# Another order of loads and calls, and head variances summed over 33 elements, in a fused cross-attention and FFN kernel

**Profiler page.** How to read it: one execution, slowest core, us unless ns; L and a number is a source line. 1 busy time by engine, 2 the same in 40 slices (tenths; PEclk the granted TensorE clock), 3 DMA queues, 4 the chain that set the end, 5 groups by cost and what they waited for, 6 DMA issues and landing times.

```text
span 182.1 us, 3899 instructions; the slowest of 8 cores (179.9 to 182.1 us)
## 1 busy us (share of the span) xinstructions
PE 169.5 (93%) x1356; PEld 119.8 (66%) x1356; DVE 159.9 (88%) x357; ACT 155.0 (85%) x342; POOL 77.1 (42%) x54
## 2 busy tenths in 40 slices
PE   7897898799899998999999999999999999999990
PEld 7866576366666685776767776867567777666650
DVE  1589989999998999999999999987899999999941
ACT  3255158999999999999999999999999999788880
POOL 7010566799699236783762696005000002111110
PEclk9999999999999999999999999999999999999997
DMA  5898999620111305800000056610000000000033
GB/s 131 214 328 191 312 301 301 257 64 5 30 59 30 136 6 166 318 2 2 0 4 0 4 160 184 228 67 7 2 0 0 4 4 0 0 0 0 0 95 90
DMA packets 8404, 16.84 MB, mean 92 GB/s; under 512 B 2774, under 2 KB 3798, under 8 KB 8384
## 3 DMA queue, kind: packets, MB, share of 16 engines
q1 hardware_dynamic: 8380, 16.58, 29.9%
q10 hardware_dynamic: 4, 0.00, 0.0%
HBM read 15.63 MB, written 0.82 MB: 90 GB/s over the span
## 4 chain that ended last, share of the span: by engine, by line
PE 53%; DVE 20%; ACT 10%; issue 6%; DMA 4%; POOL 3%; ACTq 1%; SPq 0%; DVEq 0%
PE Z L511 12%; PE Z L690 11%; PE Z L642 7%; PE Z L635 7%; PE Z L714 4%; DMA Yf<-yT 4%; ACT Pb L1249 4%; PE Z L653 4%; ACT W L1128 3%; DVE nmax L1731 2%; DVE kvar L1713 2%; POOL kr L407 2%; DVE Kb L1721 2%; DVE Kb L1706 2%; PE Z L704 2%
## 5 line engine op out<-in xcount | busy, mean ns | idle before, releaser
L407 POOL TENSOR_TENSOR kr<-kvar,half 128x16 f32<-128x16 f32 (+1 forms) x9 | 29.1, 3237 | 15.5 <-DVE kvar L1715 15.3
L1249 ACT ACTIVATE Pb<-Z,nmax 100x345 f32<-100x345 f32 x64 | 34.9, 558 | 0.6 <-DVE nmax L1731 0.4
L1731 DVE TENSOR_REDUCE nmax<-Z 100x2 f32<-100x690 f32 x32 | 27.7, 866 | 0.0
L642 PEld LDWEIGHTS Z<-ident,Pb 100*128 100x128 f32 (+1 forms) x192 | 19.0, 147 | 7.9 <-issue 3.3
L642 PE MATMUL Z<-ident,Pb 100*128 100x100 f32 (+1 forms) x192 | 23.3, 254 | 0.2
L1263 ACT ACTIVATE PTs<-Z 128x400 f32<-128x400 f32 (+1 forms) x48 | 22.9, 515 | 0.1
L690 PE MATMUL Z<-W,XQT 128*100 128x512 fp8e4 (+1 forms) x96 | 21.7, 361 | 0.1
L635 PE MATMUL Z<-KT,QT 32*100 32x361 f32 x128 | 18.1, 499 | 0.0
L1128 ACT ACTIVATE W<-RAW,wscale 128x1408 int8<-128x1408 f32 x12 | 17.9, 1510 | 0.0
L1120 ACT ACTIVATE W<-RAW 128x1408 fp8e4<-128x1408 f32 x12 | 16.6, 1383 | 0.0
L690 PEld LDWEIGHTS Z<-W,XQT 128*100 128x100 bf16 x96 | 11.2, 124 | 6.2 <-issue 1.5
(11 more groups left out here) (201 smaller groups left out, 455.6 us busy)
## 6 DMA issues: line engine op xcount, KB each, us to landing
RAW<-w1r SPq DMA_DIRECT2D x4, 704.0 KB, 16.0
RAW<-w2r SPq DMA_DIRECT2D x4, 704.0 KB, 6.4
RAW<-w3r SPq DMA_DIRECT2D x4, 704.0 KB, 4.1
Yf<-yT SPq DMA_DIRECT2D x4, 361.0 KB, 8.1
wqf<-wq SPq DMA_DIRECT2D x2, 512.0 KB, 8.7
wof<-wo SPq DMA_DIRECT2D x1, 1024.0 KB, 11.9
XC<-x SPq DMA_DIRECT2D x4, 200.0 KB
out<-OUT SPq DMA_DIRECT2D x4, 200.0 KB
```

The costliest lines, as they stand in the source:

```text
L407: pool.tensor_tensor(dst, src, half[0:rows, 0:n], ALU.pow).then_inc(ready, 1)
L642: mm = pe.transpose(S[k][0:ROWS[c], j * S1:j * S1 + S1], Pb[0:S1, g % 2, j, c * P:c * P + ROWS[c]], ident[0:S1, 0:S1])
L1249: act.activation(Pb[0:S1, g % 2, j, :], S[k][0:S1, 0:MAIN], ACT.Exp, bias=nmax[b % 2][:, h:h + 1], accum_out=rsum[b % 2][:, h:h + 1]).then ...
L1731: dve.tensor_reduce(nmax[b % 2][:, h:h + 2], Z[0:S1, k:k + 2, 0:MAIN], X, ALU.max, negate=True).then_inc(s_max, 1)
```

**Timings so far.**

| | before |
|---|---|
| median of 3 runs | 184.62 us (183.6 to 185.75) |
| span of the profiled execution, slowest core | 182.1 us |
| spans of the 8 cores | 179.9 to 182.1 us |
| median granted TensorE clock of the two dies | 0.994 and 0.994 |
| TensorE busy | 169.5 us (93%) |
| VectorE busy | 159.9 us (88%) |
| ScalarE busy | 155.0 us (85%) |
| GpSimd busy | 77.1 us (42%) |
| DMA | 16.84 MB, mean 92 GB/s |

**Task.**

```python
def ln_head(t, w, b):            # over each head's 32 elements, EPS = 1e-6
    m, v = mean(t), var(t)
    return (t - m) * rsqrt(v + EPS) * w + b
q = ln_head((layernorm(x) @ Wq + bq).heads, qn_w, qn_b)          # x: (32, 100, 512)
k = ln_head((y_main @ Wk + bk).heads, kn_w, kn_b)                # y: (32, 361, 256)
v = (y_main @ Wv + bv).heads                                     # y_main: the first 345
k_dca, v_dca = ln_head(y_dca @ Wkd + bkd), y_dca @ Wvd + bvd     # y_dca: the last 16
ctx = softmax(q kT * 32**-0.5) v + softmax(q k_dcaT * 32**-0.5) v_dca   # 16 heads
x = x + ctx @ Wo + bo
t = layernorm(x)                 # FFN: int8-like activations, ternary weights
h = silu(bitlinear(t, w1)) * bitlinear(t, w2)                    # 1408 wide
out = x + bitlinear(h, w3)
```

**Modification.** Three things. The squares of each head, scaled by 32**-0.5 before they are squared, are written into tiles of 33 elements a head whose last element holds HEAD_EPS, so that one reduction gives variance plus epsilon; a tensor_scalar after each reduction falls away. SyncE's list of loads has another order. The lists of calls of TensorE, VectorE, ScalarE and GpSimd are reordered, with other PSUM banks and, on TensorE, more explicit waits between the calls; the calls themselves and their number of matmuls stay. The long lists are cut here to their beginnings.

```diff
         XNT = pair("XNT", [P, QC * S1], early)
         Qb = sb("Qb", [S1, QD], F32, early)
-        QF = sb("QF", [P, QD], F32, early)
+        QF = sb("QF", [P, H, HD + 1], F32, early)
         Kb = [sb(f"Kb{i}", [P, QD], F32, early) for i in range(CH)]
-        Ksq = sb("Ksq", [P, QD], F32, early)
+        Ksq = sb("Ksq", [P, H, HD + 1], F32, early)
         KDT = sb("KDT", [P, NG, DK_ROWS], F32, early)
 
         Bo = sb("Bo", [P, QD], F32, early)
...
         Wkd = sb("Wkd", [P, KC, QD], F32, setup)
-        DKsq = sb("DKsq", [DK_ROWS, QD], F32, setup)
+        DKsq = sb("DKsq", [DK_ROWS, H, HD + 1], F32, setup)
         DK = sb("DK", [DK_ROWS, QD], F32, setup)
-        sb("gap1", [P, 360], F32, setup)
+        sb("gap1", [P, 344], F32, setup)
         wvf = sb("wvf", [P, KC, QD], F32, setup)
         sb("gap2", [P, 352 + 1200], F32, setup)
         Wvd = sb("Wvd", [P, KC, QD], F32, setup)
...
@@ -330,45 +330,45 @@
 
             load_wk(0)
             load_wk(1)
+            load_w(Yd, ydT, yd_loaded)
+            load_x(0)
             load_y(0)
-            load_x(0)
             load_wq(0)
             load_wq(1)
-            load_w(Yd, ydT, yd_loaded)
             load_w(Wkd, wkd, wkd_loaded)
             load_w(wvf, wv, wv_loaded)
+            load_norms()
+            load_y(1)
             load_bq()
-            load_norms()
-            load_bv()
-            load_y(1)
+            load_w(wof, wo, wo_loaded)
             load_x(1)
-            load_w(wof, wo, wo_loaded)
+            load_x(2)
             load_w(Wvd, wvd, wvd_loaded)
-            load_bo()
-            load_x(2)
+            load_piece(1)
+            load_piece(0)
+            load_piece(2)
             load_x(3)
-            load_piece(0)
-            load_piece(1)
-            load_piece(2)
-            load_piece(3)
             load_y(2)
             place_dca_v(0)
+            load_bv()
+            load_piece(3)
             place_dca_v(1)
             place_dca_v(2)
             load_y(3)
             place_dca_v(3)
-            load_piece(4)
+            load_bo()
             place_dca_v(4)
             place_dca_v(5)
+            load_piece(6)
             place_dca_v(6)
+            load_piece(4)
+            load_piece(5)
+            load_piece(7)
             place_dca_v(7)
-            load_piece(5)
-            load_piece(6)
-            load_piece(7)
-            load_piece(8)
             load_piece(9)
             load_piece(10)
             load_piece(11)
+            load_piece(8)
             store(0)
             store(1)
             store(2)
@@ -394,6 +394,9 @@
             pool.wait_ge(const_ready, 5)
             pool.tensor_tensor(centre[:, :], ident[:, :], blocks[:, :, :].rearrange("p g d -> p (g d)"), ALU.add).then_inc(const_ready, 1)
             pool.memset(kvar[:, :, :], 1.0).then_inc(kvar_set, 1)
+            pool.memset(Ksq[:, :, HD:HD + 1], HEAD_EPS).then_inc(eps_set, 1)
+            pool.memset(QF[:, :, HD:HD + 1], HEAD_EPS).then_inc(eps_set, 1)
+            pool.memset(DKsq[:, :, HD:HD + 1], HEAD_EPS).then_inc(eps_set, 1)
             pool.memset(half[:, :], -0.5).then_inc(const_ready, 1)
 
             def clear_vb():
...
@@ -440,6 +445,7 @@
                 low(CN[1][:, :, :], by_group(CF), CN[0][:, :, :], ctx_low)
 
             def rsqrt_dca():
+                pool.wait_ge(const_ready, 7)
                 pool.wait_ge(dk_step, DK_VAR)
                 rsqrt(dr[:, :], dvar[:, :], H, DK_ROWS, dk_step)
 
@@ -458,36 +464,36 @@
             rsqrt_dca()
             x_norm(1)
             k_norm(1, 0)
-            x_norm(2)
             low_w(Wo, wof, slice(0, 2), wo_high, 1, o_ready)
             low_w(Wo, wof, slice(2, 4), wo_high, 1, o_ready)
+            low_y(2)
+            x_norm(2)
             k_norm(1, 1)
-            low_y(2)
             k_norm(1, 2)
             q_norm(1)
             low_y(3)
             x_norm(3)
             k_norm(2, 0)
+            residual(0)
+            residual(1)
             q_norm(2)
             k_norm(2, 1)
             k_norm(2, 2)
-            residual(0)
             low_ctx(0)
+            residual(2)
+            residual(3)
             k_norm(3, 0)
             k_norm(3, 1)
-            residual(1)
             k_norm(3, 2)
             q_norm(3)
             low_ctx(1)
-            residual(2)
             t_rms(0)
+            low_ctx(2)
             t_rms(1)
-            residual(3)
-            low_ctx(2)
             t_rms(2)
             low_ctx(3)
+            z_rms(0)
             t_rms(3)
-            z_rms(0)
             z_rms(1)
             z_rms(2)
             z_rms(3)
@@ -609,6 +615,9 @@
             def project_v(b, c, k):
                 if b == 0 and c == 0:
                     pe.wait_ge(v_ready, 1)
+                if c == 0:
+                    pe.wait_ge(y_high, b + 1)
+                    pe.wait_ge(y_low, b + 1)
                 project_y(b, c, k, Wv, v_done)
 
             def turn_r(b, k):
...
@@ -716,399 +725,456 @@
                     mm.then_inc(y_done, 1)
 
             pe.wait_ge(ones_set, 1)
-            warm_up(7, 8)
             pe.wait_ge(const_ready, 7)
-            turn_bias(4)
-            pe.wait_ge(b_copied, 1)
-            spread_bias(4)
-            warm_up(7, 4)
-            project_k(0, 0, 3)
-            project_k(0, 1, 0)
-            turn_x(0, 7)
-            project_k(0, 2, 2)
+            warm_up(0, 8)
+            turn_bias(1)
+            warm_up(2, 4)
+            spread_bias(0)
+            project_k(0, 0, 1)
             pe.wait_ge(bk_ready, 1)
-            project_dca_k(4)
-            project_q(0, 1)
+            turn_x(0, 0)
+            project_k(0, 1, 2)
             pe.wait_ge(k_biased, 1)
-            centre_dca_k(3)
+            project_k(0, 2, 1)
+            pe.wait_ge(k_biased, 2)
+            project_dca_k(2)
             pe.wait_ge(xt_low, 1)
-            project_v(0, 0, 7)
-            pe.wait_ge(dk_step, 2)
+            pe.wait_ge(xt_high, 1)
+            project_q(0, 0)
+            pe.wait_ge(k_biased, 3)
+            centre_dca_k(1)
+            project_v(0, 0, 2)
+            turn_k(0, 0, 3)
             project_v(0, 1, 4)
-            project_v(0, 2, 6)
-            pe.wait_ge(k_biased, 3)
-            turn_k(0, 0, 2)
-            project_k(1, 0, 5)
             pe.wait_ge(q_biased, 1)
-            project_k(1, 1, 1)
-            turn_k(0, 1, 0)
+            project_v(0, 2, 0)
+            pe.wait_ge(v_copied, 1)
+            project_k(1, 0, 2)
+            pe.wait_ge(kt_full, 1)
+            turn_k(0, 1, 3)
+            pe.wait_ge(v_copied, 2)
+            project_k(1, 1, 4)
+            pe.wait_ge(v_copied, 3)
+            turn_dca(0)
+            turn_k(0, 2, 1)
             pe.wait_ge(k_biased, 4)
-            turn_k(0, 2, 5)
-            pe.wait_ge(kt_full, 1)
             project_dca_v(2)
-            pe.wait_ge(dk_step, 7)
-            turn_dca(3)
+            pe.wait_ge(dkt_full, 1)
+            turn_x(1, 0)
             pe.wait_ge(kt_full, 2)
-            turn_q(0, 0)
+            project_v(1, 0, 3)
             pe.wait_ge(kt_full, 3)
-            turn_x(1, 5)
+            turn_q(0, 1)
+            pe.wait_ge(xt_low, 2)
+            pe.wait_ge(xt_high, 2)
+            project_k(1, 2, 0)
+            pe.wait_ge(k_biased, 5)
+            scores(0, 0, 0, 4)
+            scores(0, 0, 1, 6)
+            project_q(1, 1)
             pe.wait_ge(dv_copied, 1)
-            project_k(1, 2, 2)
-            pe.wait_ge(v_copied, 3)
-            scores(0, 0, 0, 6)
...
@@ -1145,7 +1211,7 @@
 
             def square_dca(k):
                 act.wait_ge(dk_step, DK_CENTRED)
-                act.activation(DKsq[:, :], S[k][0:DK_ROWS, :], ACT.Square).then_inc(dk_step, 1)
+                act.activation(DKsq[:, :, 0:HD], heads(S[k][0:DK_ROWS, :]), ACT.Square, scale=SCALE).then_inc(dk_step, 1)
 
             def root_k():
                 act.wait_ge(k_var, CH)
@@ -1193,17 +1259,19 @@
 
             def square_q(t):
                 act.wait_ge(q_centred, t + 1)
-                need(act, q_sum, t)
-                act.activation(QF[0:S1, :], Qb[:, :], ACT.Square).then_inc(q_squared, 1)
+                need(act, q_var, t)
+                act.activation(QF[0:S1, :, 0:HD], heads(Qb[:, :]), ACT.Square, scale=SCALE).then_inc(q_squared, 1)
 
             def square_k(b, c):
                 n = CH * b + c
                 act.wait_ge(k_biased, n + 1)
-                need(act, k_sum, n)
-                act.activation(Ksq[0:ROWS[c], :], Kb[c][0:ROWS[c], :], ACT.Square).then_inc(k_squared, 1)
+                need(act, k_var, n)
+                act.activation(Ksq[0:ROWS[c], :, 0:HD], heads(Kb[c][0:ROWS[c], :]), ACT.Square, scale=SCALE).then_inc(k_squared, 1)
 
             def affine_q(t, k):
                 act.wait_ge(qt_done, t + 1)
+                if t == 0:
+                    act.wait_ge(norm_scaled, 1)
                 need(act, s_done, 2 * NG * (t - 1))
```

(285 more changed lines are left out.)

1035 lines of the change are left out of this document (448 added, 587 removed).

**Outcome.** New time over old: 1.012, so slower.

| | before | changed |
|---|---|---|
| median of 14 runs each | 184.56 us (183.59 to 185.75) | 186.60 us (185.65 to 190.07) |
| ratio to before | | 1.012 (95% interval 1.0089 to 1.0151) |
| spans of the 8 cores, profiled execution | 179.9 to 182.1 us | 180.6 to 188.2 us |
| TensorE busy on core 6 | 168.9 us | 170.6 us |
| VectorE busy on core 6 | 158.7 us | 155.1 us |

The change makes the kernel 1.2% slower, about 2 us. The profiled execution of the changed kernel was its longest, 190.07 us, and a slow one, which the ratio leaves out.

A forecast was written before the change was run, and what follows sets the result against it. TensorE was taken to hold the kernel from about 45 us on, leaving gains only in the head: -1.7 variances, +1.0 Y, -0.8 work moved into the wait, -1 gaps, about -2.5 us, giving 182.1 us, range 179.3 to 185.2.

The forecast's parts named there:

- another 1 us of the head's gaps: In the head, where TensorE stands idle 4.87 us in all, the new order of calls closes another 1 us.
- 471 ns each, 1.5 to 2 us in the head: Head variances: VectorE's second instruction, 471 ns each, goes; some five removals lie on the chain, worth 1.5 to 2 us.
- The later Y, +1.0 us: Head loads: 264 KB now go ahead of the first Y, putting it about 1 us later.
- X statistics and key parts moved into the wait, -0.8 us: Wait for first Y: X statistics and key weights' low parts are done in it instead of after it, -0.8 us.
- The strongest way to the other side: New order makes TensorE wait in the full stretch, or later Y isn't made good: 3 us lost; 0.13 for over 1% slower.

**Why the prediction was wrong.**

The forecast was 182.1 us, faster; the kernel took 186.60 us, slower by 1.2% (1.0089 to 1.0151).

**Main cause.** The new order of calls behind about 48 us costs about 3.0 us on a core. With the sums, the old loads and the new order throughout the kernel stood at 1.011 (1.006 to 1.0159) of the time before; with only the calls behind 48 us put back into the old order it stood at 1.0006 (0.9981 to 1.003). From the fifth row maximum to the last output the two took 130.62 and 127.58 us, and five of the eight cores of the changed kernel take 130.6 to 130.7 us too (the others 131.4 to 133.4). On core 6 its fifth row maximum comes 2.25 us earlier than before (47.28 against 49.53 us), and the core still ends 1.5 us later at its last output. The rest of the balance, in ratios: the sums alone 0.9969, the new order of the head added to them 1.0006 with old loads, the new order of the rest 1.011, the new loads 1.012. Which calls of the rest cost the time was shown only in part: 1.4 us lie behind the fourth attention residual, 1.6 us stay open between 48 and 154 us.

**The step that failed: the new order of calls was counted only as "another 1 us of the head's gaps", with nothing put against it.** The gaps of TensorE in 15 to 50 us did close, by 1.3 us in the mean of the eight cores (3.4 to 2.1 us), so that half of the step was right. What failed is that the new order was given no price behind the head, where it cost 3.0 us: a full TensorE was read as a floor below which nothing could fall and above which nothing would rise. Its busy time isn't a constant of its instructions: the same 1356 matmuls kept it busy for 168.9 us before and 170.6 us after on core 6, and in 80 to 110 us it was busy 30.00 of 30.00 us before and 29.65 us after. The new order of the head, on the old loads, brought no gain in time either: 1.0006 with it against 0.9969 with the old head, with intervals that just overlap.

**"471 ns each, 1.5 to 2 us in the head": right on a typical core, over-sized for the slowest.** The sums over 33 elements alone, with loads and order as before, brought 0.3%, some 0.6 us. But over all their executions on record the median core took 179.8 us against 181.4 us, 1.6 us less. In the profiled execution four cores ended at 177.3 to 177.8 us and three at 181.4 to 181.9 us, and the slowest counts. The 471 ns themselves were the mean of eight very unequal instructions on core 7, one of which took 2.16 us, beside a subtraction on GpSimd. The timelines of VectorE and GpSimd on core 7 before:

```profile
18.62 2.16 DVE L1715 TENSOR_SCALAR kvar<-kvar 128x16 f32<-128x16 f32 x1
```

```profile
18.32 2.43 POOL L404 TENSOR_TENSOR Wvlow<-wvf,Wvhigh 128x1024 fp32r<-128x1024 f32 x1 [5.84 <-ACT Wvhigh L1132]
```

The median is 174 ns, and on core 6 the mean of the same eight is 223 ns. The slow one ends at 20.78 us, as GpSimd's ends at 20.75. The Trainium skill, page "SBUF — State Buffer", section "SBUF: two separate sides", says that VectorE in a mode that uses two ports and GpSimd take a shared pair of ports exclusively, and that the later one waits for the whole instruction; this trace agrees in the wait, with 2.16 us instead of 0.17, while no row shows the mode of the instruction.

**"The later Y, +1.0 us": about right.** The first Y landed at 7.2 to 8.9 us before and at 8.5 to 10.3 us after, 1.3 us later in the mean of the eight cores. **"X statistics and key parts moved into the wait, -0.8 us": they were moved**, but the first pair of row maxima came no earlier: at 36.9 to 39.1 us before and 37.5 to 42.2 us after.

**What the prediction didn't see: the waits for X.** VectorE now asks for the first X ahead of the first Y, and waits for it up to 2.3 us; and it waits up to 3.8 us for the second X, which stands behind Wo, on three cores above all. Moving the second X ahead of Wo again gave 1.0087 (1.0064 to 1.0109): its wait went, and ScalarE waited up to 2.7 us for Wo. With the whole old load list the kernel was at 1.011, so the new loads are at most a small part.

**Beside the waits, the clock.** In the thirteen executions that the ratio counts, the granted clock of the slowest core of the changed kernel was below full by about 2.5 us' worth in the mean, against 1.6 us in thirteen executions of the kernel before (an estimate, span times what the mean clock lacks). In the traces three cores whose kernel has the new order throughout ran 3.4 us at 1.2 GHz near 121 to 126 us (two of the changed kernel, one with the old loads), and no core of the kernel before, of the sums alone or of the kernel with the old rest did in that stretch. Whether this is part of the loss or follows from it was not tested.

**The strongest way to the other side**, a wait of TensorE put into the full stretch, came near in time, 187.5 us against 186.60 measured, but it was given a chance of 0.13. It was right in place and not in kind: of the 3.0 us only 0.45 us show as idle time of TensorE, 2.6 us as busy time. Nothing in the trace had spoken for the new order of the last 130 us.

**What to carry to other kernels.**

The stretch with a full engine had no slack: a reordering that touched it cost 3.0 us and hardly showed in the busy share. Price such a reordering by the distance between two marks on another engine, such as a residual and the last output. On eight cores that load at once, look at every core's span before a term of the head is counted: a gain of 1.6 us on the median core was 0.6 us of the kernel's time. Look at the single durations behind a group's mean, for one of eight can be over half of the sum on one core (2.16 of 3.8 us) and not on another. And check every load that moves against the place where a call asks for it: the new loads were harmless with the new calls (1.012 against 1.011) and cost 4.8% with the old ones.

**What the runs showed of the hardware that was not expected.**

- Explicit waits of TensorE whose semaphore is long past cost nothing that could be measured: with 44 of 227 left out, and two in helpers, the ratio was 1.0166 (1.011 to 1.0223), not below that of the changed kernel.
- The same matmuls (1135 and 1134 are recorded) kept TensorE busy for 127.89 us in one order and 125.30 us in another, with the same mean duration of each sort to 3 ns for the large groups.
- A VectorE tensor_scalar of 0.17 us lasted 2.16 us beside one GpSimd tensor_tensor of 2.43 us, and ended with it.
- With the new loads under the old calls, a gap of 4.4 us in TensorE near 40 us went with 6.8 us at 1.2 GHz on all eight cores, seen as 0.66 in 40 to 50 us on core 6. In the changed kernel a gap of 3.85 us near 30 us on core 5 went with 0.66 in 28 to 38 us, and one of 2.49 us on core 3 with 0.83 in 30 to 40 us.
- The eight cores of one program part by up to 4.6 us in one execution (177.3 to 181.9 us) at granted clocks of 0.986 to 1.000; core 2, at 181.9 us, waited 2.7 and 1.9 us for loads for which core 4, at 177.5 us, did not wait.
